# A graph layer in fp32: three of every four tiles split into rounded parts, and the splitting spread over three engines

## What was changed

Every unit now splits three tiles. ScalarE writes a1 three times over: the three tiles to SBUF, two tiles to PSUM (two slots) and the third to PSUM (one slot). VectorE makes d for all three tiles and a2 for one, each time with a1 from PSUM; GpSimd makes a2 for the other two from SBUF. TensorE takes the products in the order h1 a1, e d, h2 a2. `small` has one bank, which VectorE reads directly; so the first two plain tiles of a block go ahead of its first split product. `x` is kept in a ring of four groups, and its rows for the sum are loaded again for each block; stores go through SyncE's queue. The first group is normalised in two halves.

```diff
-SPLIT = (3, 2)
+SPLIT = (3, 3)
...
+        lead = ctx.enter_context(nc.psum_tensor("lead", [P, 5, BM], F32R))
...
+            def trailing_parts(i, u):     # GpSimd
+                s = u % SLOTS
+                pool.wait_ge(a1_ready, split_units(i, u) + 1)
+                if not (isinstance(i, int) and i == 0 and u < FIRST + SLOTS):
+                    pool.wait_ge(unit_used, i * UNITS + (u - SLOTS + 1))
+                nc.gpsimd.tensor_tensor(a2_sb[:, s, 1:N_SPLIT, :], adj_sb[:, u % RING, 1:N_SPLIT, :],
+                                        a1_sb[:, s, 1:N_SPLIT, :].bitcast(F32), ALU.subtract).then_inc(a2_pool, 1)
...
+            def unit_split(i, odd, u, first, last):     # TensorE
+                leading_products(i, u, first)
+                cross_products(i, odd, u, last)
+                trailing_products(i, u, last).then_inc(unit_used, 1)
+
+            def begin_block(i, odd):
+                unit_plain(i, odd, 0)
+                unit_plain(i, odd, 1)
+                pe.wait_ge(small_taken, i)
+                unit_split(i, odd, 0, True, False)
+                unit_split(i, odd, 1, False, False)
...
             def leading_part(i, u):     # ScalarE
-                s, n = u % SLOTS, PARTS[u]
+                s, count = u % SLOTS, split_units(i, u) + 1
+                begun = not (isinstance(i, int) and i == 0)
                 act.wait_ge(adj_loaded[u % RING], i * (16 * LAPS) + 16 * (u // RING + 1))
-                act.wait_ge(a1_free, split_units(i, u) + 1)
-                nc.scalar.activation(a1_sb[:, s, 0:n, :], adj_sb[:, u % RING, 0:n, :],
+                if begun or u >= FIRST + SLOTS:
+                    act.wait_ge(a1_used, count - SLOTS)
+                    act.wait_ge(a2_pool, count - SLOTS)
+                nc.scalar.activation(a1_sb[:, s, :, :], adj_sb[:, u % RING, 0:N_SPLIT, :],
                                      ACT.Copy, scale=BELOW).then_inc(a1_ready, 1)
+                if begun or u >= FIRST + SLOTS:
+                    act.wait_ge(a2_dve, count - SLOTS)
+                nc.scalar.activation(lead[:, s * 2:s * 2 + 2, :], adj_sb[:, u % RING, 0:2, :],
+                                     ACT.Copy, scale=BELOW).then_inc(lead01_ready, 1)
+                if begun or u >= FIRST + 1:
+                    act.wait_ge(d_ready, count - 1)
+                nc.scalar.activation(lead[:, 4:5, :], adj_sb[:, u % RING, 2:3, :],
+                                     ACT.Copy, scale=BELOW).then_inc(lead2_ready, 1)
...
             def trailing_parts(i, u):     # VectorE
...
+                s, count = u % SLOTS, split_units(i, u) + 1
+                dve.wait_ge(lead01_ready, count)
                 if not (isinstance(i, int) and i == 0 and u < FIRST + SLOTS):
                     dve.wait_ge(unit_used, i * UNITS + (u - SLOTS + 1))
-                nc.vector.tensor_tensor(a2_sb[:, s, 0:n, :], a, a1, ALU.subtract).then_inc(a2_ready, 1)
-                nc.vector.scalar_tensor_tensor(d_sb[:, s, 0:n, :], a1, 1.0 + 1.0 / HALF, a,
+                nc.vector.scalar_tensor_tensor(d_sb[:, s, 0:2, :], lead[:, s * 2:s * 2 + 2, :].bitcast(F32),
+                                               1.0 + 1.0 / HALF, adj_sb[:, u % RING, 0:2, :],
+                                               ALU.mult, ALU.subtract)
+                nc.vector.tensor_tensor(a2_sb[:, s, 0:1, :], adj_sb[:, u % RING, 0:1, :],
+                                        lead[:, s * 2:s * 2 + 1, :].bitcast(F32), ALU.subtract).then_inc(a2_dve, 1)
+                dve.wait_ge(lead2_ready, count)
+                nc.vector.scalar_tensor_tensor(d_sb[:, s, 2:3, :], lead[:, 4:5, :].bitcast(F32),
+                                               1.0 + 1.0 / HALF, adj_sb[:, u % RING, 2:3, :],
                                                ALU.mult, ALU.subtract).then_inc(d_ready, 1)
```

More of the change, by code:

```diff
@@ L39 @@
 EARLY = 4
+X_RING = 4
 SLOTS = 2
@@ L50, in gnn_layer @@
     LAPS = UNITS // RING
+    N_SPLIT = SPLIT[0]
+    N_ALL = UNITS * N_SPLIT
     assert F == P and UNITS * TILES_U == KT and BLOCKS * BT == KT and UNITS % RING == 0 and UNITS % len(SPLIT) == 0
-    PARTS = [SPLIT[u % len(SPLIT)] for u in range(UNITS)]
-    PART0 = [sum(PARTS[:u]) for u in range(UNITS)]
-    assert FIRST % SLOTS == 0 and BLOCKS % 2 == 0
+    assert SPLIT[0] == SPLIT[1] == TILES_U - 1 and N_SPLIT == 3
+    assert FIRST % SLOTS == 0 and BLOCKS % 2 == 0 and TILES_G * P == 2 * BM
     def block_of(pair, odd):
@@ L69, in sem @@
             return ctx.enter_context(nc.semaphore(name))
[L71 to L75, removed]
+        x_sb = sb("x_sb", [P, X_RING * TILES_G, P])
+        plain_h = sb("plain_h", [P, KT - N_ALL, F])
+        h1_sb = sb("h1_sb", [P, N_ALL, F], F32R)
+        h2_sb = sb("h2_sb", [P, N_ALL, F], F32R)
+        e_sb = sb("e_sb", [P, N_ALL, F], F32R)
         adj_sb = sb("adj_sb", [P, RING, TILES_U, BM])
         early_h = sb("early_h", [P, EARLY * SPLIT_G, F])
-        a1_sb = sb("a1_sb", [P, SLOTS, max(SPLIT), BM], F32R)
-        a2_sb = sb("a2_sb", [P, SLOTS, max(SPLIT), BM], F32R)
-        d_sb = sb("d_sb", [P, SLOTS, max(SPLIT), BM], F32R)
+        a1_sb = sb("a1_sb", [P, SLOTS, N_SPLIT, BM], F32R)
+        a2_sb = sb("a2_sb", [P, SLOTS, N_SPLIT, BM], F32R)
+        d_sb = sb("d_sb", [P, SLOTS, N_SPLIT, BM], F32R)
         base_sb = sb("base_sb", [P, BM])
+        xrow_sb = sb("xrow_sb", [P, BM])
+        out_sb = sb("out_sb", [P, BM])
         identity = sb("identity", [P, P])
-        small_sb = sb("small_sb", [P, BM])
-        out_sb = sb("out_sb", [P, BM])
         stats = sb("stats", [P, TILES_G, 6])
@@ L98, in gnn_layer, with rows @@
         large = ctx.enter_context(nc.psum_tensor("large", [P, 2, BM], F32))
-        small = ctx.enter_context(nc.psum_tensor("small", [P, 2, BM], F32))
-        rows = ctx.enter_context(nc.psum_tensor("rows", [P, 2 * TILES_G, F], F32))
+        small = ctx.enter_context(nc.psum_tensor("small", [P, BM], F32))
+        lead = ctx.enter_context(nc.psum_tensor("lead", [P, 5, BM], F32R))
+        def rows(g, k):
+            return lead[:, bass.ds(g % 2 * 2 + k // BT, 1), k % BT * F:(k % BT + 1) * F].bitcast(F32)
         begin_loaded = sem("begin_loaded")
@@ L120, in gnn_layer @@
         a1_ready = sem("a1_ready")
-        a2_ready = sem("a2_ready")
+        a1_used = sem("a1_used")
+        lead01_ready = sem("lead01_ready")
+        lead2_ready = sem("lead2_ready")
+        a2_dve = sem("a2_dve")
+        a2_pool = sem("a2_pool")
         d_ready = sem("d_ready")
[L123 to L126, removed]
+        end_small_ready = sem("end_small_ready")
+        small_taken = sem("small_taken")
         base_summed = sem("base_summed")
-        partly_summed = sem("partly_summed")
         out_ready = sem("out_ready")
@@ L136, in load_x, with load_base, store @@
             def load_x(g):
-                sp.dma_start(x_sb[:, g * TILES_G:(g + 1) * TILES_G, :], x_t[g]).then_inc(x_loaded[g], 16)
+                if g >= X_RING:
+                    sp.wait_ge(rows_ready, (g - X_RING + 1) * (TILES_G // BT))
+                at = g % X_RING * TILES_G
+                sp.dma_start(x_sb[:, at:at + TILES_G, :], x_t[g]).then_inc(x_loaded[g], 16)
             def load_unit(i, u):
                 sp.dma_start(adj_sb[:, u % RING, :, :], adj_t[i, u]).then_inc(adj_loaded[u % RING], 16)
-            def load_base(i):
+            def load_base(i, group, half):
                 sp.dma_start(base_sb[:, :], h_t[i]).then_inc(base_loaded, 16)
-            x_ahead = {0: [1], 1: [2, 3], 2: [4], 3: [5], 4: [6], 5: [7]}
+                sp.dma_start(xrow_sb[:, :], x_t[group, :, half * BM:(half + 1) * BM]).then_inc(base_loaded, 16)
+            def store(i):
+                sp.wait_ge(out_ready, i)
+                sp.dma_start(out_t[i - 1], out_sb[:, :]).then_inc(stored, 16)
+            x_ahead = {0: [1], 1: [2, 3], 2: [4], 3: [5], 5: [6], 6: [7]}
             half = TILES_G // 2
@@ L155, in _, with load_block_unit @@
                     load_x(g)
-            load_base(0)
-            def load_block_unit(i, u):
+            load_base(0, 0, 0)
+            def load_block_unit(i, u, group, half):
                 sp.wait_ge(unit_used, i * UNITS + (u - RING + 1))
@@ L161, in load_block_unit @@
                 if u == RING + 4:
[L162 to L167, removed]
+                    store(i)
+                    load_base(i, group, half)
+            with sp.Fori(0, BLOCKS // 2 - 1) as pair:
+                for odd in (1, 0):
+                    for u in range(UNITS):
+                        load_block_unit(block_of(pair, odd), u, pair if odd else pair + 1, odd)
             for u in range(UNITS - 1):
-                load_block_unit(BLOCKS - 1, u)
+                load_block_unit(BLOCKS - 1, u, GROUPS - 1, 1)
             sp.wait_ge(unit_used, BLOCKS * UNITS - RING)
@@ L175, in _ @@
                              adj_t[BLOCKS - 1, UNITS - 1, :, at:at + half, :]).then_inc(loaded, 16)
+            store(BLOCKS)
```

(211 more changed lines are left out.)

43 lines of the change are left out of this document (4 added, 39 removed).

## What the kernel has to compute

```python
def reference(x, adj, L0_gnn_h):          # x (8192, 128), adj (8192, 8192), h (8192, 128), all float32
    h = jnp.maximum(_layernorm(x, axis=-1), 0.0)      # eps 1e-05
    x = x + (1.0 - 0.1) * (adj @ h) + 0.1 * L0_gnn_h
    return x
```

## Where the time went without the edit

| what | value |
|---|---|
| time, median of 3 | 812.54 us (812.37 to 812.6) |
| span of the profiled execution | 810.3 us |
| TensorE matmul busy | 792.4 us (98%) |
| VectorE busy | 763.9 us (94%) |
| ScalarE busy | 359.0 us (44%) |
| GpSimd busy | 7.9 us (1%) |
| DMA | 281.18 MB, mean 347 GB/s; 420 GB/s in the second of 40 slices |
| granted TensorE clock | 9 of 10 or more in every slice |
| chain that ended last | PE 72%, DVE 16%, issue 7%, ACT 3% |

### One profiled run, no edit

One profiled execution on the slowest core, in us unless ns is written; L12 is line 12 of the kernel. 1 busy time (PEld: TensorE's weight loads), 2 busy tenths in 40 slices (PEclk: granted clock), 3 DMA queues, 4 the chain that ended last, 5 costly groups with the idle time before them and its releaser, 6 DMA issues.

```text
span 810.3 us, 8943 instructions
## 1 busy us (share of the span) xinstructions
PE 792.4 (98%) x2725; PEld 507.9 (63%) x2725; DVE 763.9 (94%) x706; ACT 359.0 (44%) x357; POOL 7.9 (1%) x14
## 2 busy tenths in 40 slices
PE   5999999999999999999999999999999999999998
PEld 3446666666666666666666666666666666666665
DVE  5879999999999999999999999999999999999996
ACT  4764444443444444444444444434344344344442
POOL 0110000000000000000000000000000000000000
PEclk9999999999999999999999999999999999999999
DMA  8999999999999999999999999999999999999980
GB/s 344 420 385 341 365 349 336 379 347 362 355 343 358 355 362 347 361 351 343 374 342 370 347 344 369 348 356 356 354 352 353 363 343 369 347 342 374 347 312 14
DMA packets 42923, 281.18 MB, mean 347 GB/s; under 512 B 4768, under 2 KB 4768, under 8 KB 10272
## 3 DMA queue, kind: packets, MB, share of 16 engines
q1 hardware_dynamic: 40608, 276.84, 91.0%
q10 hardware_dynamic: 2304, 4.20, 1.3%
HBM read 276.82 MB, written 4.19 MB: 347 GB/s over the span
## 4 chain that ended last, share of the span: by engine, by line
PE 72%; DVE 16%; issue 7%; ACT 3%; DMA 1%; DVEq 1%; ACTq 0%; SPq 0%
PE large L237 30%; PE large L228 14%; PE small L214 13%; PE small L218 13%; DVE d_sb L455 7%; DVE a_sb L454 6%; ACT a_sb L342 3%; PE large L258 1%; DVE base_sb L435 1%; DMA x_sb<-x_t 1%; DVE stats L381 1%; PE rows L198 0%; ACT plain_h L300 0%; DVEq L381 0%; ACT early_h L300 0%
## 5 line engine op out<-in xcount | busy, mean ns | idle before, releaser
L342 ACT ACTIVATE a_sb<-adj_sb 128x1536 fp32r<-128x1536 f32 x245 | 311.8, 1273 | 418.9 <-PE large L228 418.9
L454 DVE TENSOR_TENSOR a_sb<-adj_sb,a_sb 128x1536 fp32r<-128x1536 f32 x245 | 364.7, 1489 | 22.7 <-ACT a_sb L342 22.6
L455 DVE SCALAR_TENSOR_TENSOR d_sb<-a_sb,adj_sb 128x1536 fp32r<-128x1536 f32 x245 | 364.6, 1488 | 0.0
L237 PE MATMUL large<-adj_sb,plain_h 128*128 128x512 f32 x738 | 356.5, 592 | 0.0
L214 PE MATMUL small<-a_sb,h_sb 128*128 128x512 f32 x613 | 280.1, 554 | 0.0
L214 PEld LDWEIGHTS small<-a_sb,h_sb 128*128 128x128 f32 x613 | 116.0, 189 | 122.6 <-issue 88.2
L237 PEld LDWEIGHTS large<-adj_sb,plain_h 128*128 128x128 f32 x738 | 139.0, 188 | 79.8 <-issue 59.6
L228 PE MATMUL large<-d_sb,e_sb 128*128 128x512 f32 x613 | 182.5, 395 | 3.6 <-DVE d_sb L455 3.6
L218 PE MATMUL small<-a_sb,h_sb 128*128 128x512 f32 x613 | 181.5, 393 | 0.0
L228 PEld LDWEIGHTS large<-d_sb,e_sb 128*128 128x128 f32 x613 | 113.8, 188 | 35.9 <-DVE d_sb L455 10.5
L218 PEld LDWEIGHTS small<-a_sb,h_sb 128*128 128x128 f32 x613 | 115.0, 188 | 27.3
(11 more groups left out here) (29 smaller groups left out, 73.3 us busy)
## 6 DMA issues: line engine op xcount, KB each, us to landing
adj_sb<-adj_t SPq DMA_DIRECT2D x255, 1024.0 KB, 4.8
base_sb<-h_t SPq DMA_DIRECT2D x16, 256.0 KB, 4.9
out_t<-out_sb ACTq DMA_DIRECT2D x16, 256.0 KB, 3.2
x_sb<-x_t SPq DMA_DIRECT2D x7, 512.0 KB, 13.5
adj_sb<-adj_t SPq DMA_DIRECT2D x2, 512.0 KB, 5.0
x_sb<-x_t SPq DMA_DIRECT2D x2, 256.0 KB, 3.2
```

Source lines behind the costliest of these rows:

```text
L237: mm = nc.tensor.matmul(large[:, odd, :], stationary(u, k), adj_sb[:, u % RING, k, :], start=(u == 0 and k == k0), stop=False)
L342: nc.scalar.activation(a1_sb[:, s, 0:n, :], adj_sb[:, u % RING, 0:n, :], ACT.Copy, scale=BELOW).then_inc(a1_ready, 1)
L454: nc.vector.tensor_tensor(a2_sb[:, s, 0:n, :], a, a1, ALU.subtract).then_inc(a2_ready, 1)
L455: nc.vector.scalar_tensor_tensor(d_sb[:, s, 0:n, :], a1, 1.0 + 1.0 / HALF, a, ALU.mult, ALU.subtract).then_inc(d_ready, 1)
```

## Measured

New time over old: 1.013, so slower.

The kernel with the change took 822.65 us (median of 4, 821.19 to 824.12) against 812.57 us before (812.37 to 812.82): 1.013 of the time, 95% interval 1.0116 to 1.0144. It is slower by 10 us, where 796 us was forecast. The profiled execution took 821.19 us, its span is 819.1 us.

What follows compares the result with a forecast made beforehand. The prediction took TensorE to bound the kernel: 122 units at 0.16 us give 19.5 us less, or 793 us, with the other engines fitting 2.94 us per unit. It forecast 796 us, between 787 and 816, with chance 0.78 for faster.

Steps and rivals of the forecast that it cites:

- the sum behind the forecast, 793 us: Whole kernel: 122 two-tile units become three-tile units at 0.16 us each, 19.5 us less, giving 793 us.
- TensorE bounds the kernel, and a third split tile is worth 0.16 us in 122 units: TensorE, busy 98% of the span: units with three split tiles take 2.94 us, those with two 3.10 us.
- ScalarE fits by overlap, 2.87 us per unit: ScalarE's three writes per unit: 3.17 us singly, some 2.87 us back to back, with about 0.1 us of each hidden.
- The adverse way that the prediction named: ScalarE's writes do not overlap and set the pace at 3.17 us per unit: 849 us; slower overall had chance 0.17.
- GpSimd's subtraction fits: GpSimd's new two-input subtraction of 1024 elements per unit was claimed to fit 2.94 us, even at 2.9 us.
- the bounds: GpSimd's subtraction: 1.45 us scaled from a one-input row, and twice that, 2.9 us, for the second input.
- That VectorE fits the 2.94 us of a unit: VectorE in a three-tile unit: its elements fall from 3072 to 2048, what a two-tile unit has now, so it fits.
- The memory traffic fits: Memory traffic per us rises by some 5%; early slices of the page moved more, so it was expected to fit.
- the two-slot buffers and the single small bank leave slack: Waits on these buffers were claimed to leave slack: two plain tiles cover the copy of the single small bank.

## Afterwards

### Why the prediction was wrong

The prediction was 796 us and faster; the kernel became slower, 822.65 us. The main cause is shown: VectorE's sum 0.1 h + x, one 128x512 op per block with both operands in SBUF, did not get through beside GpSimd's subtraction, which now runs in every unit. It took 2.69 us instead of 0.69, made the next d 1.98 us late and held TensorE up by 1.46 us (timeline of one block; the sum took 2.68 us or more in all sixteen). With GpSimd made to wait until that op had ended, and nothing else changed, the op took 0.68 us and the kernel 799.8 us, faster than before (ratio 0.985); with one operand of the op read from PSUM, 801.3 us. So some 23 us of the 27 us by which the forecast was missed are this one op. Against the sum behind the forecast, 793 us, the miss is 30 us, and the start (below) has 4.5 to 5.8 us of the other 7. The two were not put right together in one run.

Point by point:

- **TensorE bounds the kernel, and a third split tile is worth 0.16 us in 122 units: right.** A unit takes 2.945 us, and a block took 47.43 us both with GpSimd waiting for the sum and with one operand of the sum in PSUM, 1.33 us less than before (48.76 us); eight two-tile units a block at 0.16 us make 1.28 us.
- **ScalarE fits by overlap, 2.87 us per unit: right, with two errors that cancel.** Its three writes start 2.84 us apart from unit to unit where it catches up (418.80, then 421.64 us, in the timeline of the kernel with the change). Singly they took 3.07 us by their means and not 3.17, and 0.23 us of that was hidden and not 0.3. The adverse way that the prediction named, ScalarE at 3.17 us per unit, did not come.
- **GpSimd's subtraction fits: right.** It took 2.40 us; the bounds had been 1.45 and 2.9 us. The Trainium skill, GPSIMD Engine Reference, section 3.1, gives 4497 ns for 2048 elements; half of that, an estimate, is 2.25 us. The trace has 7% more.
- **That VectorE fits the 2.94 us of a unit: here it failed.** VectorE's work per unit was counted in elements, 2048 instead of 3072, and that fits. The wait behind GpSimd was put at nothing: what was not looked at was the one op per block with both operands in SBUF, and what GpSimd's new work would hold up. The change moved a1 into PSUM for VectorE's ops of every unit, and those did run beside GpSimd at their usual length (1.22 us for 1024 elements in both kernels); the sum was left with two SBUF operands. In the steady state d is ready some 0.48 us ahead of its product (403.07 against 403.55 us in the trace), so a delay of 1.98 us on VectorE becomes 1.5 us on TensorE.
- **The memory traffic fits: right.** A rise of 5% was stated; the prediction's own terms give 4% (2.5% for the shorter time, 1.5% for the 4.2 MB of x loaded again). With GpSimd made to wait the mean was 358 GB/s against 347 before, 3%.
- **The start was left out of the sum.** The change puts the transposes behind each early unit, and the first split unit took 8.18 us, against 3.58 us before (56.14 to 59.72). With the transposes ahead of the units again the kernel took 816.85 us, and the span was 4.5 us shorter.
- **What stays open:** the prediction had the two-slot buffers and the single small bank leave slack, but a pause of some 0.3 us stands in the third unit of a block. Summing the large bank four units later changed nothing (822.47 us), so it isn't that sum. The order of a block's begin, two plain tiles ahead of the first split product, delays the release of ScalarE's slot: ScalarE begins the third unit 0.08 us after those products have ended. That may be the cause; no run changed it. The pause is hardly part of the miss, as the kernel before lost about as much: 48.76 us a block, where eight pairs of units at 2.94 and 3.10 us make 48.3.

The exclusion could have been read before the change was made. In the trace of the kernel before, seven of GpSimd's eight scalings took 0.72 us; the eighth met VectorE's split work:

```profile
54.93 1.75 DVE L454 TENSOR_TENSOR a_sb<-adj_sb,a_sb 128x1536 fp32r<-128x1536 f32 x1
55.10 2.17 POOL L186 TENSOR_SCALAR e_sb<-e_sb 128x640 fp32r<-128x640 f32 x1 [3.39 <-DVE e_sb L418]
...
56.60 2.27 DVE L455 SCALAR_TENSOR_TENSOR d_sb<-a_sb,adj_sb 128x1536 fp32r<-128x1536 f32 x1
```

GpSimd's op takes 2.17 us beside a VectorE op that began earlier and had two SBUF operands; and the next VectorE op takes 2.27 us instead of 1.75. Here whichever began first ran on at its usual length, and the other waited. The Trainium skill, SBUF — State Buffer, section "Who interferes with whom", has the rule for this: a VectorE instruction with two SBUF inputs contends with a GpSimd instruction that reads SBUF, and the order of issue decides which of the two is blocked. The traces agree: begun 0.27 us behind GpSimd's subtraction, VectorE's sum ended 0.55 us after it with two SBUF operands, and ran its 0.68 us beside it with one.

### What to carry to other kernels

Before work is given to GpSimd, list every VectorE op that has two SBUF operands, the rare ones too, and see which GpSimd op each would fall beside: here an op of 0.7 us came to last longer than the 2.4 us of the GpSimd op it met. Where it must stay, order the two: a wait on the engine that has room cost nothing here and gave back 23 us (in an undisturbed unit GpSimd's pieces were ready at 408.08 us, and TensorE's products with them began at 410.13). And time lost in every block shows in the distance between two like events a block apart: here 48.87 us, where sixteen units make 47.1.

### What the runs showed of the hardware that was not expected

- After a pause TensorE ran slower for a while. In the kernel with the change TensorE waited 1.58 us, worked 0.96 us, did nothing from 59.85 to 62.26 us, and the granted clock over 64 to 66 us was 0.50, the lower of its two levels (1.2 GHz); two plain products took 1.91 us there and 1.02 us at 1.00. With the early transposes, where the one wait was 0.83 us, the clock stayed at 1.00. Windows of the kernel with the change (busy us by engine, granted clock, DMA share, GB/s):

```profile
60.00:62.00 2.00, 0.00 (x0) 0.00 (x0) 2.00 (x3) 2.00 (x3) 1.92 (x2) 1.00 0.53 213
62.00:64.00 2.00, 1.74 (x5) 1.41 (x6) 1.58 (x3) 2.00 (x3) 2.00 (x2) 0.72 0.00 0
64.00:66.00 2.00, 2.00 (x5) 0.99 (x3) 1.58 (x3) 1.95 (x3) 2.00 (x2) 0.50 0.40 49
```

- The profile can name the wrong engine when two end at almost the same time: for TensorE's pause of 1.17 us it gave GpSimd, which ended at 416.88 us, where the instruction waited for VectorE alone, which ended at 416.85 us.
